# Layer norm inputs of TensorE turned by transposing DMAs instead of by f32 transposes on TensorE, in an attention and feed-forward kernel on eight cores

### What does this kernel compute?

```python
x = x + LN(attention(LN(x)))     # x: (4, 4096, 2048) f32, LN over the last axis
x = x + LN(ffn(LN(x)))
# attention, 16 heads of 128, chunks of 64 tokens, causal, linear:
q, k, v = (LN(x) @ w.T for w in (wq, wk, wv))
q = (q @ fq1.T + b) * (q @ fq2.T + b)      # k in the same manner
kv = sum of k_chunk.T @ v_chunk over the chunks before
o = q_chunk @ kv + tril(q_chunk @ k_chunk.T) @ v_chunk
o = rmsnorm(o) * norm_w ;  return o @ wo.T
# ffn: weight made of 4 bits per entry from pweight and nweight
w = einsum('oin,n->oi', sigmoid(pweight) - sigmoid(nweight), exps * mask) * scale
return LN(x) @ w.T + bias
```

### Which lines change?

The three parts of the change are these. First, a normalised block is split by token: ScalarE casts the whole block to bf16 (xh), VectorE writes the difference in place as bf16, and ScalarE issues two transposing DMAs of 128 x 2048 bf16 into ln_h and ln_l (for the last tile into o_h and o_l), each waiting until the one before it has landed and until TensorE has read the old contents. The transposes, their identity and their PSUM banks go. Second, inserted stages of "o" and "f" run after a step's queries and before `rest` of that step, a step later than before, with other PSUM banks and other waits. Third, the bias of the feed-forward product comes as a piece of the ring, 4 KB for each stage, instead of a tile of its own. The tables at the top move the norms' places by two half steps.

```diff
 EPS = 1e-5
 
 
-N2_AT = {4: 0, 5: 1, 6: 2, 7: 3}
-N3_AT = {5: 0, 6: 1, 7: 2, 8: 3}
-T3_AT = {6: 0, 7: 1, 8: 2, 9: 3}
-N4_AT = {10: 0, 11: 1, 12: 2, 13: 3}
-N1_AT = {14: 0, 16: 1, 18: 2, 20: 3}
-T1_AT = {15: 0, 17: 1, 19: 2, 21: 3}
+N2_AT = {6: 0, 7: 1, 8: 2, 9: 3}
+N3_AT = {7: 0, 8: 1, 9: 2, 10: 3}
+T3_AT = {8: 0, 9: 1, 10: 2, 11: 3}
+N4_AT = {12: 0, 13: 1, 14: 2, 15: 3}
+N1_AT = {16: 0, 18: 1, 20: 2, 22: 3}
+T1_AT = {17: 0, 19: 1, 21: 2, 23: 3}
 
 P1_AT = {2: 0, 4: 1, 6: 2, 8: 3}
-PT_AT = {4: 0, 6: 1, 8: 2, 10: 3}
+PT_AT = {3: 0, 5: 1, 7: 2, 9: 3}
 
 
...
 for _t in range(3):
-    STAGES_AT[16 * _t + 17] = [("o", _t, fb, ALL) for fb in range(4)]
+    STAGES_AT[16 * _t + 18] = [("o", _t, fb, ALL) for fb in range(4)]
 for _t in range(2):
-    STAGES_AT[16 * _t + 20] = [("f", _t, fb, ALL) for fb in range(4)]
+    STAGES_AT[16 * _t + 21] = [("f", _t, fb, ALL) for fb in range(4)]
...
     def stage(name, t, fb):
+        if name == "f":
+            plan.append(("b", fb, False))
         for ic in range(16):
...
 
+        def turned(n):
+
+
+            if n < 4:
+                return ln_h[n % 2], ln_l[n % 2], ENDS["k", 16 * n - 17] if n >= 2 else 0
+            if n in (4, 5):
+                return ln_h[n % 2], ln_l[n % 2], ENDS["k", 16 * n - 17]
+            if n in (6, 8, 10):
+                t = (n - 6) // 2
+                return ln_h[t % 2], ln_l[t % 2], ENDS["q", 64 + 16 * t + 15]
+            if n in (7, 9):
+                t = (n - 7) // 2
+                return ln_h[t % 2], ln_l[t % 2], ENDS["f", t, 3, 0]
+            return o_h, o_l, ENDS["o", 3, 3, 0]
+
...
         PO = stack.enter_context(nc.psum_tensor("po", [128, 512], F32))
         PS = stack.enter_context(nc.psum_tensor("ps", [128, 512], F32))
         VP = (PV, PQ, PO, PS)
-        WB = ((PK, PQ, PV, PS), (PF[0], PF[1], PX, PO))
+        WB = ((PK, PS, PX, PO), (PF[0], PF[1], PQ, PV))
         EA, EB = (PQ, PV, PF[0], PK), (PF[1], PX, PS, PO)
         END_BANKS = ((PS, PK, PQ, PV), (PK, PQ, PV, PF[0]), (PK, PF[1], PX, PS),
-                     EA, EB, EA, EB, EA) + ((PQ, PV), (PO, PS)) * 4
...
                                                       if x[0] == "q")))
+                if name == "b":
+                    if n < ENDS["f", 0, 0, 0]:
+                        sync.wait_ge(st_bias, 32)
+                    sync.dma_start(piece(n)[0:2, 0:512], sc_bias[:, pid * 512:(pid + 1) * 512]
+                                   ).then_inc(ld_r[n % R], 16)
+                    continue
...
 
-            def transposes(src, parity_before):
-
-                nonlocal n_ln
-                base = n_ln
-                tensor.wait_ge(ln_x, base // 4 + 1)
-                tensor.wait_ge(fm_x, n_map)
-                tensor.wait_ge(ln_lo, base)
-                if parity_before and copied > 0:
-                    tensor.wait_ge(wt_ev, copied)
-                for grp in range(4):
-                    if grp == 2:
-                        tensor.wait_ge(sta, n_kv)
-                    if grp == 3:
-                        tensor.wait_ge(ln_lo, base + 1)
-                    for j in range(4):
-                        at = (grp * 4 + j) * 128
-                        e = tensor.transpose(TR[grp][:, j * 128:(j + 1) * 128],
-                                             src[:, at:at + 128], id128f[:])
-                    e.then_inc(ln_tr, 1)
-                n_ln += 4
-
             def ln_of(t):
                 return ln_h[t % 2], ln_l[t % 2]
 
...
                         e = mm3(VP[tb][:], lh[:, at], ll[:, at], w[:, 0:512], w[:, 512:1024],
                                 ic == 0, ic == 15)
                     e.then_inc(rg_use, 1)
-                    if j == 1 and window is not None:
-                        transposes(obuf[:, (window % 2) * D:(window % 2 + 1) * D], False)
 
             def projection(bank, w, j, lh, ll):
                 for i in range(4):
...
                 e.then_inc(kv_mm, 1)
                 n_kv += 1
 
-            tensor.wait_ge(ld_id, 16)
-            for tb in range(4):
-                transposes(obuf[:, tb * D:(tb + 1) * D], False)
-            tensor.wait_ge(fm_lo, 1)
             for s in range(-3, NPS + 1):
                 t, h = s // H, s % H
-                values_part(s, PT_AT.get(h) if 0 <= s < NPS else None)
+                values_part(s)
+                if s == 1:
+                    tensor.wait_ge(fm_lo, 1)
                 if s >= 1:
                     map_early(s - 1)
                 if 0 <= s < NPS:
...
 
                 nonlocal copied
-                ah, al = (o_h, o_l) if name == "o" else ln_of(min(n, 2))
+                ah, al = (o_h, o_l) if name == "o" or n == 3 else ln_of(n)
                 if name == "f":
+                    bias = take("b", fb)[0:2, 0:512]
                     for i in range(len(tbs)):
-                        tensor.matmul(banks[i][:], ones2[:], bias2[:, fb * 512:(fb + 1) * 512],
-                                      start=True, stop=False)
+                        e = tensor.matmul(banks[i][:], ones2[:], bias, start=True, stop=False)
+                    e.then_inc(rg_use, 1)
                 for ic in range(16):
                     w = take(name, fb * 16 + ic)
                     if name == "o" and fb == 0 and ic in (0, 15):
                 for (name, n, fb, tbs) in STAGES_AT.get(f, []):
                     if fb == 0:
                         tensor.wait_ge(ks_lo, 65 + f)
+                        tensor.wait_ge(sc_m, f - 1)
+                        tensor.wait_ge(sta, n_kv)
+                        tensor.wait_ge(o_n, f - 1)
+                    elif fb == 1:
+                        tensor.wait_ge(fm_x, n_map)
                         tensor.wait_ge(qs_lo, 1 + f)
                         tensor.wait_ge(vf_lo, f)
-                        tensor.wait_ge(sc_m, f)
-                    elif fb == 1:
-                        tensor.wait_ge(fm_x, n_map)
-                        tensor.wait_ge(sta, n_kv)
-                        tensor.wait_ge(o_n, f - 1)
-                        tensor.wait_ge(ln_lo, n_ln)
                     else:
                         tensor.wait_ge(wt_ev, COPIED[name, n, fb - 2, 3])
                     if name == "f" and fb == 0:
-                        tensor.wait_ge(ln_lo, n_ln)
-                        tensor.wait_ge(ld_bias, 16)
+                        tensor.wait_ge(ld_lnh, 16 * (28 + 8 * n))
+                        tensor.wait_ge(ld_lnl, 16 * (28 + 8 * n))
                         tensor.wait_ge(ones_ok, 1)
                     stage_matmuls(name, n, fb, tbs, WB[fb % 2])
...
                         values(8 + 2 * j)
                         values(9 + 2 * j)
                     projection(PQ, take("q", h * 4 + j), j, lh, ll)
-                    if j == 1:
-                        window(t, 2 * h + 1)
+                stages(f)
+                if copied > 0:
+                    tensor.wait_ge(wt_ev, copied)
                 rest(f)
-                stages(f)
...
                 next_stage()
             tensor.wait_ge(wt_ev, COPIED["o", 3, 2, 3])
             next_stage()
-            for tb in range(4):
-                transposes(obuf[:, row4(tb)], True)
-            tensor.wait_ge(ln_lo, n_ln)
-            before = [COPIED["f", 2, 3, 3]] * 2 + [COPIED["f", 3, fb, pair + 1]
+            before = [COPIED["o", 3, 3, 3]] * 2 + [COPIED["f", 3, fb, pair + 1]
                                                    for pair in (0, 2) for fb in range(4)]
             for k in range(8):
                 tensor.wait_ge(wt_ev, before[k])
+                if k % 4 == 0:
+                    tensor.wait_ge(ld_lnh, 16 * (46 + k // 2))
+                    tensor.wait_ge(ld_lnl, 16 * (46 + k // 2))
                 next_stage()
 
 
         @block.scalar
         def _(scalar):
             n_ln = 0
+            n_turn = 0
...
-            def norm_high(t, tb):
+            def turned_part(n, tb, l):
+
+                used = turned(n)[2]
+                if used > 0:
+                    scalar.wait_ge(rg_use, used)
+                return turned(n)[l].rearrange("p (ic c) -> p ic c", ic=NIC)[
+                    :, :, tb * 128:(tb + 1) * 128]
+
+            def norm_high(blk):
+
                 nonlocal n_ln
-                dst = ln_h[t % 2].rearrange("p (ic tt) -> p ic tt", ic=NIC)
-                for grp in range(4):
-                    n_ln += 1
-                    scalar.wait_ge(ln_tr, n_ln)
-                    scalar.copy(dst[:, grp * 4:(grp + 1) * 4, tb * 128:(tb + 1) * 128],
-                                TR[grp].rearrange("p (j c) -> p j c", j=4)).then_inc(ln_hi, 1)
+                n_ln += 1
+                src = x0h[n_ln - 1] if n_ln <= 4 else xh[:]
+                scalar.wait_ge(ln_x, n_ln)
+                if n_ln > 4:
+                    scalar.wait_ge(ld_lnh, 16 * (n_ln - 1))
+                scalar.copy(src, blk).then_inc(ln_hi, 1)
+                dst = turned_part((n_ln - 1) // 4, (n_ln - 1) % 4, 0)
```

(133 more changed lines are left out.)

17 lines of the change are left out of this document (2 added, 15 removed).

### Where does the old version spend its time?

The page is one execution under the profiler, slowest core; times in us unless marked ns, Lnnn a source line. Parts: engine busy times, 40 slices in busy tenths (PEclk is TensorE's granted clock), DMA queues, the critical chain, the costliest instruction groups (busy, mean ns, idle before and its releaser), DMA issues.

```text
span 5426.9 us, 78953 instructions; the slowest of 8 cores (5406.3 to 5426.9 us)
## 1 busy us (share of the span) xinstructions
PE 5266.0 (97%) x27712; PEld 2570.5 (47%) x27712; DVE 2072.2 (38%) x3427; ACT 1197.1 (22%) x1769; POOL 268.3 (5%) x477
## 2 busy tenths in 40 slices
PE   7999999999999999999999999999999999999988
PEld 3554544545544454444445444444544444444443
DVE  4655655655644554215044220503422052230051
ACT  2332333323323333102012110201211021120010
POOL 1221100101000000000000000000000000000000
PEclk9999999999999999999999999999999999999999
DMA  7988777777778888546377753737766377643356
GB/s 233 284 255 243 227 224 238 238 229 244 227 216 252 253 252 248 148 128 188 99 230 205 189 161 101 215 99 216 200 194 172 102 214 188 185 123 115 103 175 188
DMA packets 574097, 1058.75 MB, mean 195 GB/s; under 512 B 187250, under 2 KB 187378, under 8 KB 546068
## 3 DMA queue, kind: packets, MB, share of 16 engines
q1 hardware_dynamic: 369988, 679.64, 43.3%
q0 software_dynamic: 63456, 339.84, 19.2%
q10 hardware_dynamic: 140272, 34.22, 4.2%
HBM read 906.68 MB, written 113.25 MB: 188 GB/s over the span
## 4 chain that ended last, share of the span: by engine, by line
PE 91%; DVE 3%; DMA 2%; ACT 1%; issue 1%; DVEq 1%; ACTq 1%; POOLq 0%; SPq 0%
PE pk L587 9%; PE pk L588 9%; PE pk L589 9%; PE pq L587 6%; PE pq L588 6%; PE pq L589 6%; PE pv L587 6%; PE pv L589 6%; PE pv L588 6%; PE pf L587 3%; PE pf L588 3%; PE pf L589 3%; PE po L587 3%; PE po L588 3%; PE po L589 3%; PE ps L587 2%
## 5 line engine op out<-in xcount | busy, mean ns | idle before, releaser
L587 PE MATMUL pk<-ln_h,ring 128*128 128x512 bf16 x2048 | 778.3, 380 | 7.5 <-DVE vb L1205 7.5
L588 PE MATMUL pk<-ln_l,ring 128*128 128x512 bf16 x2048 | 778.1, 380 | 0.0
L589 PE MATMUL pk<-ln_h,ring 128*128 128x512 bf16 x2048 | 778.0, 380 | 0.0
L587 PE MATMUL pv<-ring,ln_h 128*128 128x512 bf16 x1408 | 535.0, 380 | 12.9 <-DMA ring<-sc_wv 6.8
L588 PE MATMUL pv<-ring,ln_h 128*128 128x512 bf16 x1408 | 535.0, 380 | 0.0
L589 PE MATMUL pv<-ring,ln_l 128*128 128x512 bf16 x1408 | 534.9, 380 | 0.0
L1437 DVE BATCH_NORM_STATS2 mvs<-abuf 128x6 f32<-128x512 f32 x96 | 59.4, 681 | 967.8 <-ACT abuf L1070 967.8
L587 PE MATMUL pq<-ln_h,ring 128*128 128x512 bf16 x1024 | 390.5, 381 | 12.3 <-DMA ring<-sc_wq 12.2
L588 PE MATMUL pq<-ln_l,ring 128*128 128x512 bf16 x1024 | 390.5, 381 | 0.0
L589 PE MATMUL pq<-ln_h,ring 128*128 128x512 bf16 x1024 | 390.3, 381 | 0.0
L589 PEld LDWEIGHTS pk<-ln_h,ring 128*128 128x128 bf16 x2048 | 200.8, 98 | 242.9 <-issue 2.4
(11 more groups left out here) (327 smaller groups left out, 9022.7 us busy)
## 6 DMA issues: line engine op xcount, KB each, us to landing
ring<-sc_wv SPq DMA_DIRECT2D x1168, 256.0 KB, 4.1
ring<-sc_wk SPq DMA_DIRECT2D x448, 256.0 KB, 3.7
ring<-sc_wf SPq DMA_DIRECT2D x320, 256.0 KB, 2.8
ring<-sc_wq SPq DMA_DIRECT2D x256, 256.0 KB, 3.4
ring<-sc_wo SPq DMA_DIRECT2D x256, 256.0 KB, 2.6
abuf<-pw POOLq DMA_DIRECT2D x45, 1024.0 KB, 9.3
abuf<-nw POOLq DMA_DIRECT2D x45, 1024.0 KB, 11.5
xs<-xo POOLq DMA_DIRECT2D x25, 1024.0 KB, 9.1
```

The lines of the kernel that those rows point to most:

```text
L587: tensor.matmul(out, lT_hi, r_hi, start=start, stop=False)
L588: tensor.matmul(out, lT_hi, r_lo, start=False, stop=False)
L589: return tensor.matmul(out, lT_lo, r_hi, start=False, stop=stop)
```

### How long did it take before?

| what | before |
|---|---|
| time, median of 3 runs | 5450.72 us (5426.76 to 6162.43) |
| time of the profiled execution | 5428.47 us |
| its span on the slowest core, core 3 | 5426.9 us |
| spans of the 8 cores | 5406.3 to 5426.9 us |
| TensorE (PE) busy | 5266.0 us, 97% |
| VectorE (DVE) busy | 2072.2 us, 38% |
| ScalarE (ACT) busy | 1197.1 us, 22% |
| share of the chain that ended last: PE | 91% |
| share of the chain: DVE, DMA, ACT | 3%, 2%, 1% |
| DMA queue of the ring, q1: share of 16 engines | 43.3% |
| DMA queue that ScalarE issues to, q10 | 140272 packets, 34.22 MB, 4.2% |
| mean granted TensorE clock, core 3 | 0.989 |

### What happened to the run time?

Change in run time: +3.0%.

The changed kernel is slower: 1.0295 times the time of the kernel before, 95% interval 1.0269 to 1.0321. Its undisturbed executions took 5578.8 to 5608.4 us; five of the six of the kernel before took 5426.8 to 5450.7 us. In other executions the cores of one die or of both ran at a lower clock (the medians with them are 5704.8 and 5435.6 us), and all comparisons here leave such cores out.

A forecast was written before the change was run, and what follows sets the result against it. The prediction took TensorE to bound the kernel: 105 us of busy time plus 50 us of waits gave 155 us, less 25 us for the DMAs and moved stages, 130 us saved, so 5300 us, range 5240 to 5390 us.

The forecast's parts named there:

- TensorE's queue sets the end: Whole kernel: TensorE is busy 5266.0 of 5426.9 us, so what leaves its queue without a wait shortens the end almost one for one.
- 105 us: TensorE's queue: busy time saved by removing 768 f32 transposes, 120.4 us less 15 us for the start.
- 50 us of waits: TensorE's idle time just before the transposes, mostly for VectorE's evictions: of 74.8 us, all but an estimated 25 us returns.
- 155: TensorE: total gain from removing the transposes, 105 us of busy time plus 50 us of waits.
- the 25 us taken off for the DMAs: ScalarE's queue and the ring: allowance of 25 us against the gain for 96 transposing DMAs and the inserted stages' other place.
- The strongest way to the other side: Large transposes hold up ScalarE's queue or the ring; TensorE waits about 4 us for each of 88, giving 5625 us.
- the chance of 0.09: Whole kernel: chance given to the changed kernel being slower by over 2%.
- a loss of 352 us: TensorE's waits in the slower case: about 4 us for each of the 88 large transposes behind the start.

### Why was the prediction wrong?

The prediction was 5300 us, 130 us under the kernel before; it came out at 5579 to 5608 us. The main cause is that ScalarE itself is held while it issues a transposing DMA of 512 KB: on core 7 for 3.7 us in the median and up to 12.2 us, 409 us for 96 of them. The casts that free PSUM and feed TensorE stand behind the issue in ScalarE's order, and TensorE waits for them. With these DMAs cut to a sixteenth from the ninth block on (the rest of each block is left out) and all else kept, the kernel took 5365 to 5373 us; with 3.9 us of idle casts put on ScalarE behind each short one, and no further bytes, it took 5523 to 5531 us.

Point by point:

- That TensorE's queue sets the end, and that what leaves it shortens the end, held. Its busy time fell from 5259.9 to 5167.1 us on core 7 with the short transposes. The prediction counted 105 us there, and 93 us came.
- That 50 us of waits would go with the transposes was wrong. Even with the short transposes TensorE's idle time rose, from 150.1 to 191.7 us: the waits before the transposes went, and others came. The first product waits 57.2 us for the first tile, where it began at 50.7 us. The waits for vb and kt_l, two tiles whose high parts ScalarE casts for TensorE, rose from 7.5 to 68.0 us, because ScalarE now has the root, the cast and the issue of a norm in a row ahead of the evictions. So what the transposes gave back was 51 us on core 7 (5410.0 to 5358.8), or 64 us by the times of the whole kernels (means of 5432.9 and 5368.5 us), and not 155.
- The step that failed is the 25 us taken off for the DMAs. It read "one of 128 KB lands after 4.9 us; if four times the data takes up to four times as long, a block's pair needs some 20 to 40 us, which fits into the steps between a norm and its use". That the landing fits was right: it took 7.9 and 9.4 us in the medians of core 7, less than feared. But landing is not what a transfer costs the engine that issues it. The term measured about 228 us (5596.3 against 5368.5 us, the means with whole and with short transposes).
- The strongest way to the other side that the prediction named was this one, with 4 us for each of 88 transposes and 5625 us. The mechanism was the one that came, and the chance of 0.09 was too low. That its time was so near is partly luck: it counted a loss of 352 us, which was 228, and a gain of 155 us, which was 64. The row of the 128 KB issue, 1.19 us on ScalarE's sequencer, stood in the trace of the kernel before; four times that is 4.8 us, near the mean of 4.3 us that came.

How the 228 us divide: the casts held ScalarE for 310 us and cost 159 us. The large issues hold it for 409 us, the short ones for 152 us, so 257 us more; in the proportion of the casts that is about 132 us, an estimate. Plain transfers near them in number of packets, issued by SyncE, cost 29 us. Some 67 us are left that no run took apart. Where they lie can be read on core 7: against the kernel with the idle casts, TensorE in the changed kernel waited 40 us more on weight pieces (51.4 against 11.0 us) and was busy 26.5 us longer, and waited 16 us less for vb and kt_l. So they are not more waiting for ScalarE's casts. Whether the traffic of the large transposes makes the pieces late, or their uneven holds, up to 12.2 us against the even 3.9 us of the casts, was not taken apart. The plain transfers made TensorE wait on the pieces too, for 70.1 us, but its waits for vb and kt_l fell by 49 us in return. A lower clock is within these sums: from 1000 to 1500 us core 7 of the changed kernel stood still for 34 us and was granted 0.96 in the mean, partly the lower of the two levels (1.2 GHz) and mostly the upper (2.4 GHz); with the short transposes it stood still for 4 us and was granted 1.00, the upper level throughout:

```profile
1000.00:1500.00 500.00, 465.68 (x2411) 229.02 (x2410) 272.57 (x403) 160.76 (x153) 45.56 (x80) 0.96 0.80 237
```

```profile
1000.00:1500.00 500.00, 495.93 (x2617) 245.00 (x2615) 289.42 (x430) 169.23 (x162) 48.24 (x84) 1.00 0.75 239
```

The first row is the changed kernel, the second the one with short transposes (us, busy PE, PEld, DVE, ACT, POOL, clock, DMA share, GB/s). The place of the issue alone does not mend it: moved behind the cast of kt_h and behind the second pass's evictions, the issues held back the next tile, k_l, in place of kt_l, and the four cores that kept their clock took 5528 to 5553 us, where single cores of the changed kernel took 5522 to 5607 us. Cut into four DMAs of 128 KB each, they held ScalarE for longer, 571 us in place of 429 us on core 1, and the kernel took 5652 us.

Whether another engine could bear the issue is open. The Trainium skill ("DMA: Bandwidth & Descriptors", Silent corruption: two transposing streams in flight at once) says that transposes issued from SyncE and from ScalarE can corrupt each other when both are in flight. Since kt and the attention's output are transposed from ScalarE's queue, moving the large ones alone to SyncE was not tried, nor was moving all of them together, and no run here shows either.

### What carries over to other kernels?

A DMA is priced by two times: when it lands, and how long its issuing engine stands in the issue; the second is paid in the order of that engine, whose busy share leaves it out. Before work is moved from the engine that sets the end to an engine at 20%, look for the longest gap in that engine's order between two results that somebody waits for: here a hold that was moved within the order came back as a wait for the next result (kt_l fell from 64.8 to 6.1 us, k_l rose from 1.7 to 54.6 us). A variant with the transfers cut small and the order left whole prices the rest of a change in one run.

### What did the runs show of the hardware?

- The shortest issue of a transposing DMA from ScalarE took 1.09 us for 32 KB, 1.19 us for 128 KB and 1.37 us for 512 KB (core 7), so the shortest hardly depends on the size; but for 512 KB the median was 3.7 us and the longest 12.2 us there, and 21.0 us on core 6. The six issues over 9 us on core 7 belong to transfers that landed after 15.3 to 18.1 us, the nine under 1.4 us to transfers that landed after 4.3 to 10.6 us. What holds an issue beyond the minimum was not taken apart.
- Four transposes of 128 KB in place of one of 512 KB did not free ScalarE: their issues took 571 us in all in place of 429 us (core 1).
- 72 plain transfers of 512 KB in rows of 256 bytes, issued by SyncE beside the ring, cost 29 us, although they took 4.1 points of the DMA engines' time.
